# Graph attention on eight cores: three buffers of probabilities, scores three graphs ahead, key chunks earlier, all probabilities normalised by GpSimd

## The chip, the cores and the metric

The kernel runs on the eight cores of one Trainium2 chip. Each core computes eight of the 64 graphs, with the same program and no exchange between cores. The metric is the device time of the slowest core in microseconds (us), the median of several executions.

## The reference

x has 64 graphs of 128 nodes with 384 features; adj has 64 matrices of 128 x 128. Four layers follow one another, each preceded by a layer norm and a relu and added to x:

```python
h = relu(layernorm(x)); x = x + attention(h, adj + adj, L0)      # 12 heads of 32
h = relu(layernorm(x)); x = x + graph_convolution(h, adj, L1)
h = relu(layernorm(x)); x = x + two_convolutions(h, adj, L2)
h = relu(layernorm(x)); x = x + attention(h, adj, L3)

def attention(h, bias):
    q, k, v = h @ Wq.T, h @ Wk.T, h @ Wv.T + bv                  # split into heads
    a = q @ k.T * 384 ** -0.5 + bias                             # per head, 128 x 128
    a = softmax(where(row is all 0, -inf, a)), nan to 0
    return (a @ v) @ Wo.T + bo
```

A convolution takes a softmax of h @ h.T, masks it by adj, normalises it, and mixes three projections of h with its upper part, lower part and diagonal.

## The kernel before, in words

Each engine has its own queue, written out by hand; the order in a queue is the order of the calls, and semaphores join the queues. The kernel has five passes over the core's eight graphs: the first attention (graphs a = 0 to 7), three convolutions (24 steps c), and the late attention (a = 8 to 15). t is a % 8, and u counts the steps of all passes from 0 to 39. Matrix products in the projections are sums of three products of rounded high and low parts (lines 338 to 340), nine matmuls each.

**Banks.** TensorE writes to eight banks. Four hold the scores of one graph (`score_bank`), one the heads, one the output projection. Two (`pair_bank`) are shared in turn by the chunks of q and k (of four graphs at once), the values of one graph and the transposed probabilities. A table (`uses_of_pair`, L202) lists their uses in order; a use waits (`wait_free`, L368) until the use two before it has been copied out.

**A graph a in attention.** TensorE: `scores(a)` (L436, 24 small matmuls), after VectorE has read all scores of a - 1. VectorE, in three chunks of four heads: `add_bias` (L1071) writes the biased scores to `probs`, `find_abs` (L1085) their largest absolute value. ScalarE: `exponentials` (L717) with their row sums. VectorE: `invert_sums` (L1092). GpSimd: `normalise_probs` (L941), three chunks; for the last graph of an attention GpSimd does one and VectorE the other two (L1100). TensorE: `transpose_probs` (L465), copied to `probsT` by ScalarE (L726) or, for the pairs in `PROBS_BY_VECTOR`, by VectorE; then `weigh_values` (L476), the rounding of the heads on ScalarE (L733) and their split on VectorE (L1115), and in the next step `project_out` (L492) and `keep_y` (L1126).

`probs` has two buffers, taken by a % 2, so `add_bias` of a + 2 waits for the transposes of a. `attention_step(a)` on TensorE (L528) transposes a, makes the scores and values of a + 2 and projects the heads of a - 1. The q and k chunks of the second group of four graphs are made inside: q in `start_attention` (L505), k in steps 0 and 1, each copied by ScalarE (`keep_q`, L712) or VectorE (`keep_k`, L1062).

**Beside the steps.** Every weight is loaded by SP, rounded (`round_weight`, L698, ScalarE, in the steps given by `SPLIT_IN_STEP`) and its low part made by GpSimd (L917). From step 4 on the graphs are normalised for the first convolution: moments on VectorE (L1041), the deviation on GpSimd (`deviation_in_step`, L912) and `normalise` on ScalarE (L685); the first of them, graph 0, is transposed by `transpose_g(0)` (L575) on TensorE ahead of step 6, and `split_gT` (L963) follows on GpSimd. GpSimd also adds the output bias to x (`add_out_bias`, L935).

## Time and profile before

| | |
|---|---|
| median of 3 runs | 372.11 us (371.82 to 372.26) |
| profiled execution | 371.52 us; span of its slowest core 369.6 us |
| spans of the cores | 367.5 to 369.6 us |
| PE busy | 343.3 us, 93% |
| DVE busy | 268.7 us, 73% |
| ACT busy | 218.0 us, 59% |
| POOL busy | 175.6 us, 48% |

The profile is of one execution, and its tables are of the slowest core, core 3. PE is TensorE, PEld its weight loads, DVE VectorE, ACT ScalarE, POOL GpSimd. "Idle before" an instruction names the one that released it. Ends of matmuls are modelled, so that a busy time can run a little into the next instruction; the distance between two starts is the better measure of pace. PEclk is the share of full speed that TensorE's clock was granted.

### The profile page before, as it was taken

How to read it: one execution, taken by the hardware profiler on the slowest of the kernel's cores; microseconds unless marked ns; L12 is line 12 of the kernel's file. 1: busy time of each engine (PE TensorE's matmuls, PEld its weight loads, DVE VectorE, ACT ScalarE, POOL GpSimd, SP SyncE). 2: the span in 40 equal slices, each digit the busy share in tenths (PEclk: the TensorE clock that was granted, in tenths of full speed). 3: DMA queues.
4: the chain of work that ended last, by engine and by line, in shares of the span. 5: the costliest groups of instructions: out<-in, count | busy, mean ns of one | idle time of the engine just before them, and what ended most of it. 6: DMA issues, size and time to landing. Idle time of an engine off the chain costs nothing.

```text
span 369.5 us, 7604 instructions; the slowest of 8 cores (367.5 to 369.6 us)
## 1 busy us (share of the span) xinstructions
PE 343.3 (93%) x2496; PEld 296.1 (80%) x2496; DVE 268.7 (73%) x1074; ACT 218.0 (59%) x722; POOL 175.6 (48%) x250
## 2 busy tenths in 40 slices
PE   1798899999899999999999999999999997999985
PEld 1587688887788899898989988998988776888864
DVE  3738666889877887767666766777773496769994
ACT  3455876998543454645654433555444389959871
POOL 2131377586842547544554441476622207526562
PEclk9999989999999999999999999999999999999999
DMA  7962014220200044040018022005002000000101
GB/s 179 215 152 67 1 45 127 66 67 4 66 0 2 1 72 101 0 128 3 2 33 137 3 69 62 1 3 106 2 0 64 1 3 1 2 24 21 45 24 64
DMA packets 13078, 18.11 MB, mean 49 GB/s; under 512 B 880, under 2 KB 13040, under 8 KB 13040
## 3 DMA queue, kind: packets, MB, share of 16 engines
q1 hardware_dynamic: 12896, 17.44, 19.4%
q8 instruction: 20, 0.33, 0.4%
q14 instruction: 18, 0.15, 0.2%
q10 hardware_dynamic: 144, 0.20, 0.2%
HBM read 16.06 MB, written 1.57 MB: 48 GB/s over the span
## 4 chain that ended last, share of the span: by engine, by line
PE 74%; ACT 10%; DVE 9%; issue 2%; DMA 2%; POOL 1%; SPq 0%; POOLq 0%; DVEq 0%
PE bank L338 17%; PE bank L340 16%; PE bank L339 16%; ACT probs L722 6%; PE bank L594 5%; PE bank L472 4%; PE bank L609 4%; PE bank L607 4%; DVE probs L1079 3%; DMA weights<-weight 2%; PE bank L486 2%; PE bank L585 2%; PE bank L451 2%; DVE row_abs L1089 2%; ACT probsT L731 1%
## 5 line engine op out<-in xcount | busy, mean ns | idle before, releaser
L338 PE MATMUL bank<-weights_high,odd_high 128*128 128x384 f32 x240 | 91.0, 379 | 0.0
L339 PE MATMUL bank<-weights_low,odd_high 128*128 128x384 f32 x240 | 80.4, 335 | 0.0
L722 ACT ACTIVATE probs<-probs,neg_row_max 128x128 f32<-128x128 f32 x192 | 74.7, 399 | 6.0 <-DVE row_abs L1089 6.0
L946 POOL TENSOR_TENSOR probs<-probs,inv_kept 128x512 f32<-128x512 f32 x44 | 45.6, 1063 | 62.7 <-DVE inv_kept L1097 62.6
L340 PE MATMUL bank<-weights_high,odd_high 128*128 128x384 f32 x216 | 72.7, 336 | 0.0
L338 PEld LDWEIGHTS bank<-weights_high,odd_high 128*128 128x128 f32 x240 | 45.3, 189 | 3.2 <-issue 0.2
L339 PEld LDWEIGHTS bank<-weights_low,odd_high 128*128 128x128 f32 x240 | 45.3, 189 | 3.0
L1079 DVE CUSTOM_DVE_ANT_0 probs<-adj,bank 128x128 f32<-128x128 f32 x192 | 43.3, 281 | 3.5 <-PE bank L451 3.5
L340 PEld LDWEIGHTS bank<-weights_high,odd_high 128*128 128x128 f32 x216 | 40.5, 188 | 0.0
L1208 DVE TENSOR_TENSOR qT<-bank,vectors 128x384 f32<-128x384 f32 x48 | 26.6, 554 | 18.1 <-PE bank L340 18.1
L822 ACT ACTIVATE probsT<-bank,o_sum 128x384 f32<-128x384 f32 x24 | 13.9, 581 | 40.4 <-DVE bank L1256 40.4
L722 ACT ACTIVATION_READ_ACCUMULATOR probs<-probs,neg_row_max 128x1 f32 x192 | 37.7, 196 | 0.0
L472 PE MATMUL bank<-consts,probs 128*128 128x128 f32 x192 | 29.0, 286 | 4.9 <-POOL probs L946 1.9
L1089 DVE TENSOR_REDUCE row_abs<-probs 128x4 f32<-128x512 f32 x48 | 32.7, 683 | 1.1
L903 POOL TENSOR_TENSOR rstd<-var_eps,minus_half 128x1 f32<-128x1 f32 x32 | 17.6, 549 | 30.1 <-DVE var_eps L1039 28.2
L472 PEld LDWEIGHTS bank<-consts,probs 128*128 128x128 f32 x192 | 21.5, 144 | 11.0 <-issue 4.7
L965 POOL TENSOR_TENSOR odd_high<-qT,odd_high 128x384 fp32r<-128x384 f32 x24 | 24.2, 1009 | 9.4 <-ACT odd_high L810 9.4
L731 ACT COPY probsT<-bank 128x512 f32<-128x512 f32 x36 | 20.0, 585 | 14.6 <-PE bank L472 14.5
L930 POOL TENSOR_TENSOR weights_low<-weights,weights_high 128x384 fp32r<-128x384 f32 x27 | 27.0, 1016 | 0.0
L689 ACT ACTIVATE hs<-x,shift,rstd 128x384 f32<-128x384 f32 x32 | 22.5, 714 | 7.5 <-POOL shift L909 6.1
L970 POOL TENSOR_SCALAR o_var_eps<-o_squares,denom_eps 128x1 f32<-128x1 f32 x24 | 6.4, 265 | 41.1 <-ACT probsT L822 41.0
L814 ACT ACTIVATE neg_max_scaled<-neg_max 128x1 f32<-128x1 f32 x24 | 4.9, 203 | 30.8 <-DVE neg_max L1221 30.8
(107 smaller groups left out, 825.9 us busy)
## 6 DMA issues: line engine op xcount, KB each, us to landing
weights<-weight SPq DMA_DIRECT2D x17, 576.0 KB, 4.7
vectors<-vector SPq DMA_DIRECT2D x19, 192.0 KB, 8.3
x<-x_in SPq DMA_DIRECT2D x8, 192.0 KB, 8.1
y_out<-x SPq DMA_DIRECT2D x8, 192.0 KB, 2.0
adj<-adj_in SPq DMA_DIRECT2D x2, 256.0 KB, 11.2
consts<-consts_in ACTq DMA_DIRECT2D x1, 192.0 KB, 3.3
```

The source lines that it names most:

```text
L338: pe.matmul(to, left_high, right_high, start=c == 0, stop=False)
L339: pe.matmul(to, left_high, right_low, start=False, stop=False)
L340: return pe.matmul(to, left_low, right_high, start=False, stop=c == CHUNKS - 1)
L472: mm = pe.transpose(probsT_bank(a, m)[:, g * 128:(g + 1) * 128], probs[:, a % 2, m * PER_CHUNK + g], ident)
L722: ins = act.activation(probs[:, a % 2, h], probs[:, a % 2, h], ACT.Exp, scale=-1.0, bias=neg_row_max[:, a % 2, h:h + 1], accum_out=row_sum ...
L731: act.copy(flat(probsT[:, m]), probsT_bank(a, m)[:, :]).then_inc(probsT_kept_act, 1)
L930: ins = pool.tensor_tensor(weights_low[:, s, k], weights[:, i % RAW, k], weights_high[:, s, k].bitcast(F32), ALU.subtract)
L946: pool.tensor_tensor(probs[:, a % 2, at], probs[:, a % 2, at], inv_kept[:, a % 2, at].unsqueeze(2).to_broadcast([128, PER_CHUNK, NODES]), ...
L965: pool.tensor_tensor(flat(gT_low[:, c % 2]), flat(gT[:, c % 2]), flat(gT_high[:, c % 2]).bitcast(F32), ALU.subtract).then_inc(gT_split, 1)
L1079: ins = dve.tensor_tensor_reduce(out=probs[:, a % 2, h], in0=adj[:, a % GRAPHS], in1=score_bank[g][:, m * NODES:(m + 1) * NODES], scale=-B ...
L1089: dve.tensor_reduce(row_abs[:, a % 2, at], probs[:, a % 2, at], AX.X, ALU.max, apply_absolute_value=True).then_inc(abs_found, 1)
L1208: dve.tensor_tensor(to[:], from_bank[:, 0:FEATURES], vector(pass_of_conv(c), v), ALU.add).then_inc(kept, 1)
```

## The change

`probs` and the small row vectors get three buffers (`AHEAD`), indexed by a % 3, and `add_bias(a)` waits for the transposes of a - 3. `values` goes from six buffers to three. On TensorE the first key chunk of the second group and the scores of the third graph go to the opening; the other two key chunks and the scores of the fourth graph to step 0, and from step 1 on each step makes the scores of a + 3. ScalarE, VectorE and GpSimd are ordered to match. GpSimd normalises all three chunks of every graph. VectorE copies three sets of transposed probabilities in each attention, not six. Weight 6 is rounded and split in step 5, not 3. The moments of graph 0 go from step 4 to the beginning of step 5, those of graph 1 from step 6 to step 5, with their deviations on GpSimd behind step 5's normalisation. No transfer is added or taken away.

The diff, without the places in which only `% 2` becomes `% AHEAD`:

```diff
 SLOTS, RAW = 6, 2
-SPLIT_IN_STEP = {0: 3, 1: 4, 2: 5, 3: 6, 9: 7, 11: 8, 13: 9, 17: 10, 19: 11, 21: 12, 25: 13, 26: 14, 28: 15, 32: 16}
+SPLIT_IN_STEP = {0: 3, 1: 4, 2: 5, 5: 6, 9: 7, 11: 8, 13: 9, 17: 10, 19: 11, 21: 12, 25: 13, 26: 14, 28: 15, 32: 16}
 VECTORS = 5
-PROBS_BY_VECTOR = ((5, 1), (6, 0), (6, 1), (6, 2), (7, 1), (7, 2))
-VALUES = 6
+PROBS_BY_VECTOR = ((5, 1), (6, 1), (7, 1))
+AHEAD, VALUES_AHEAD = 3, 2
+VALUES = 3
 def build(nc, x_in, adj_in, consts_in, weights_in, vectors_in, out):
...
     begin = ([("v", 0, 0), ("h", 1, 2), ("v", 1, 0)] if late else [("h", 1, 2), ("v", 0, 0), ("v", 1, 0)])
-    begin += [("q", 1, m) for m in range(CHUNKS)]
+    begin += [("q", 1, m) for m in range(CHUNKS)] + [("k", 1, 0)]
     steps = []
     for t in range(GRAPHS):
         steps += [("t", t, m) for m in range(CHUNKS)]
-        if t + 2 < GRAPHS:
-            steps.append(("v", t + 2, 0))
-        steps += [("k", 1, m) for m in {0: (0,), 1: (1, 2)}.get(t, ())]
+        if t + VALUES_AHEAD < GRAPHS:
+            steps.append(("v", t + VALUES_AHEAD, 0))
+        if t == 0:
+            steps += [("k", 1, 1), ("k", 1, 2)]
     return first + begin + steps
...
     def transpose_probs(a, m):
-        if a % GRAPHS == GRAPHS - 1 and m > 0:
-            pe.wait_ge(last_probs_ready, (CHUNKS - 1) * (a // GRAPHS) + m)
-        else:
-            pe.wait_ge(probs_ready, CHUNKS * a + m + 1 - (CHUNKS - 1) * (a // GRAPHS))
+        pe.wait_ge(probs_ready, CHUNKS * a + m + 1)
         wait_free(a // GRAPHS, "t", a % GRAPHS, m)
...
             project_q(n, m)
+        project_k(n, 0)
+        scores(a0 + 2)
     def attention_step(a):
         t, n = a % GRAPHS, a // GROUP + 1
-        if t + 2 < GRAPHS:
+        if t + VALUES_AHEAD < GRAPHS:
             transpose_probs(a, 0)
-            scores(a + 2)
+            if 0 < t < GRAPHS - AHEAD:
+                scores(a + AHEAD)
             transpose_probs(a, 1)
             transpose_probs(a, 2)
             if t > 0:
                 project_out(a - 1)
-            project_v(a + 2)
-            if t == 1:
+            project_v(a + VALUES_AHEAD)
+            if t == 0:
                 project_k(n, 1)
+                scores(a + AHEAD)
+                project_k(n, 2)
             weigh_values(a, 0)
             weigh_values(a, 1)
             weigh_values(a, 2)
-            if t < 2:
-                project_k(n, 2 * t)
             return
...
             exponentials(a0, 2)
+            keep_q(n, 0)
             exponentials(a0 + 1, 0)
-            keep_q(n, 0)
         exponentials(a0 + 1, 1)
...
     def attention_step(u, a):
         t = a % GRAPHS
         keep_probsT(a, 0)
+        if t == 0:
+            keep_probsT(a, 1)
+            keep_probsT(a, 2)
+            exponentials(a + 2, 0)
+            exponentials(a + 2, 1)
+            if u in SPLIT_IN_STEP:
+                round_weight(SPLIT_IN_STEP[u])
+            exponentials(a + 2, 2)
+            exponentials(a + 3, 0)
+            return
+        round_headsT(a - 1)
+        if t + VALUES_AHEAD < GRAPHS:
+            exponentials(a + 2, 1)
+        keep_probsT(a, 1)
         if a == GRAPHS - 2:
             keep_gT(0)
-        if t + 2 < GRAPHS:
-            if t > 0:
-                round_headsT(a - 1)
-            if t + 3 == GRAPHS:
-                exponentials(a + 1, 1)
-                keep_probsT(a, 1)
-            if t > 0:
-                exponentials(a + 1, 2)
-            if t + 3 < GRAPHS:
-                keep_probsT(a, 1)
-            keep_probsT(a, 2)
-        elif t + 2 == GRAPHS:
-            exponentials(a + 1, 1)
-            exponentials(a + 1, 2)
+        keep_probsT(a, 2)
+        if t + VALUES_AHEAD < GRAPHS:
+            exponentials(a + 2, 2)
+        if t + AHEAD < GRAPHS:
+            exponentials(a + 3, 0)
         if u == FIRST_CONV - 1:
             conv_exponentials(0)
-        if t + 2 == GRAPHS:
-            round_headsT(a)
-        elif u < FIRST_CONV:
-            if t + 1 == GRAPHS:
-                normalise_of_step(u - 2)
+        if u < FIRST_CONV:
             normalise_of_step(u - 1)
+        if u in SPLIT_IN_STEP:
+            round_weight(SPLIT_IN_STEP[u])
         if a == LAST:
             round_last_headsT()
         elif t + 1 == GRAPHS:
-            round_headsT(a)
-        if u in SPLIT_IN_STEP:
-            round_weight(SPLIT_IN_STEP[u])
-        if t + 2 < GRAPHS:
-            exponentials(a + 2, 0)
-        if t + 4 < GRAPHS:
-            exponentials(a + 2, 1)
-        elif t + 3 == GRAPHS:
             round_headsT(a)
...
     def normalise_probs(a):
         pool.wait_ge(sums_guarded, a + 1)
-        for m in range(CHUNKS if a % GRAPHS < GRAPHS - 1 else 1):
+        for m in range(CHUNKS):
             at = slice(m * PER_CHUNK, (m + 1) * PER_CHUNK)
                                ALU.mult).then_inc(probs_ready, 1)
     def attention_step(u, a):
+        if a == GRAPHS - 2:
+            split_gT(0)
         if a % GRAPHS + 1 < GRAPHS:
             normalise_probs(a + 1)
         add_out_bias(a)
-        if a == GRAPHS - 3:
-            split_gT(0)
-        elif u < FIRST_CONV:
-            if a == GRAPHS - 2:
+        if GRAPHS - 3 <= u < FIRST_CONV:
+            if u == GRAPHS - 3:
                 deviation_in_step(u - 1)
...
     def add_bias(a, m):
         dve.wait_ge(scores_made, a + 1)
-        if a % GRAPHS >= 2:
-            dve.wait_ge(probsT_made, CHUNKS * (a - 2) + m + 1)
+        if a % GRAPHS >= AHEAD:
+            dve.wait_ge(probsT_made, CHUNKS * (a - AHEAD) + m + 1)
...
-    def normalise_probs(a):
-        dve.wait_ge(sums_guarded, a + 1)
-        for m in range(1, CHUNKS):
-            at = slice(m * PER_CHUNK, (m + 1) * PER_CHUNK)
-                              ALU.mult).then_inc(last_probs_ready, 1)
...
             keep_v(a0 + 1)
+            invert_sums(a0)
+            add_bias(a0 + 1, 0)
+            find_abs(a0 + 1, 0)
+            add_bias(a0 + 1, 1)
         else:
...
             keep_v(a0 + 1)
-        add_bias(a0 + 1, 0)
-        find_abs(a0 + 1, 0)
-        add_bias(a0 + 1, 1)
+            add_bias(a0 + 1, 0)
+            find_abs(a0 + 1, 0)
+            add_bias(a0 + 1, 1)
+            invert_sums(a0)
         find_abs(a0 + 1, 1)
         add_bias(a0 + 1, 2)
-        invert_sums(a0)
         find_abs(a0 + 1, 2)
+        keep_k(n, 0)
         invert_sums(a0 + 1)
+        for m in range(CHUNKS):
+            add_bias(a0 + 2, m)
+            find_abs(a0 + 2, m)
     def attention_step(u, a):
         t, n = a % GRAPHS, a // GROUP + 1
-        if t + 2 < GRAPHS:
-            if t > 1:
-                keep_y(a - 2)
-            if t > 0:
-                split_headsT(a - 1)
-            add_bias(a + 2, 0)
-            keep_probsT(a, 1)
-            find_abs(a + 2, 0)
-            add_bias(a + 2, 1)
-            if t > 0:
-                invert_sums(a + 1)
-            find_abs(a + 2, 1)
-            add_bias(a + 2, 2)
-            find_abs(a + 2, 2)
+        if t == 0:
             keep_v(a + 2)
-            if t == 1:
-                keep_k(n, 1)
-        else:
-            keep_probsT(a, 0)
-            split_headsT(a - 1)
+            keep_k(n, 1)
+            add_bias(a + 3, 0)
+            find_abs(a + 3, 0)
+            add_bias(a + 3, 1)
+            keep_k(n, 2)
+            find_abs(a + 3, 1)
+            add_bias(a + 3, 2)
+            find_abs(a + 3, 2)
+            return
+        if a == GRAPHS - 3:
+            moments_in_step(u - 1)
+        if t > 1:
             keep_y(a - 2)
-            keep_probsT(a, 1)
-            keep_probsT(a, 2)
-            if u == FIRST_CONV - 1:
-                conv_max(0)
-                attention_rows(0)
-            if t + 2 == GRAPHS:
-                invert_sums(a + 1)
-                normalise_probs(a + 1)
-        if u < FIRST_CONV and t != GRAPHS - 3:
-            if t == GRAPHS - 2:
-                moments_in_step(u - 1)
+        split_headsT(a - 1)
+        if t + 1 < GRAPHS:
+            invert_sums(a + 1)
+        keep_probsT(a, 1)
+        if t + AHEAD < GRAPHS:
+            for m in range(CHUNKS):
+                add_bias(a + AHEAD, m)
+                find_abs(a + AHEAD, m)
+        if t + VALUES_AHEAD < GRAPHS:
+            keep_v(a + VALUES_AHEAD)
+        if u == FIRST_CONV - 1:
+            conv_max(0)
+            attention_rows(0)
+        if GRAPHS - 3 <= u < FIRST_CONV:
             moments_in_step(u)
-        if t < 2:
-            keep_k(n, 2 * t)
     BL, BR, BS, GAMMA, BETA = range(5)
```

## Rows read from the trace of the kernel before

**Rows 1.** The cores: span from first to last instruction, mean granted TensorE clock.

```profile
core 0: 367.9 us, clock 1.000
...
core 3: 369.6 us, clock 0.995
```

**Rows 2.** 46 to 50 us, cores 0, 3: PE, PEld, DVE, ACT, POOL busy; clock.

```profile
46.00:50.00 4.00, 3.80 (x42) 3.02 (x41) 3.90 (x25) 3.71 (x12) 4.00 (x5) 1.00 0.02 4
...
46.00:50.00 4.00, 3.90 (x16) 3.71 (x17) 3.93 (x27) 2.96 (x7) 3.89 (x5) 0.57 0.01 4
```

**Rows 3.** Busy time by stretch, slowest core, columns as in rows 2.

```profile
64.08:85.48 21.40, 20.02 (x235) 17.04 (x234) 18.34 (x96) 20.00 (x78) 15.56 (x13) 1.00 0.28 69
85.48:93.20 7.72, 6.72 (x82) 5.73 (x79) 7.57 (x39) 7.03 (x29) 4.75 (x7) 1.00 0.06 8
93.20:103.25 10.05, 9.03 (x76) 7.10 (x76) 9.10 (x24) 5.09 (x21) 7.98 (x11) 1.00 0.17 57
334.25:340.74 6.49, 6.49 (x83) 5.71 (x79) 5.86 (x33) 6.17 (x27) 3.61 (x5) 1.00 0.08 30
353.72:363.57 9.85, 7.76 (x70) 6.13 (x66) 8.92 (x19) 4.80 (x21) 6.95 (x7) 1.00 0.11 40
```

**Rows 4.** TensorE in order of time, opening of the first attention: start, us, line, shapes.

```profile
44.18 0.66 PE L472 MATMUL bank<-consts,probs 128*128 128x128 f32 x4 [1.34 <-POOL probs L946]
```

**Rows 5.** ScalarE in order of time: a q copy, and a graph normalised for the convolution.

```profile
43.36 0.57 ACT L710 ACTIVATE qT<-bank 128x512 f32<-128x512 f32 x1
...
90.59 0.71 ACT L689 ACTIVATE hs<-x,shift,rstd 128x384 f32<-128x384 f32 x1
```

**Rows 6.** TensorE in order of time, late attention: opening, then a middle step.

```profile
306.56 0.50 PE L338 MATMUL bank<-odd_high,weights_high 128*128 128x512 f32 x1 [1.47 <-ACT qT L710]
...
308.75 0.60 PE L472 MATMUL bank<-consts,probs 128*128 128x128 f32 x4
...
341.33 0.95 PE L451 MATMUL bank<-kT,qT 32*128 32x128 f32 x24
342.21 1.09 PE L472 MATMUL bank<-consts,probs 128*128 128x128 f32 x8
```

**Rows 7.** VectorE in order of time: biases, maximum, next biases; a key copy.

```profile
46.07 0.27 DVE L1079 CUSTOM_DVE_ANT_0 probs<-adj,bank 128x128 f32<-128x128 f32 x1
...
47.01 0.69 DVE L1089 TENSOR_REDUCE row_abs<-probs 128x4 f32<-128x512 f32 x1
47.62 0.28 DVE L1079 CUSTOM_DVE_ANT_0 probs<-adj,bank 128x128 f32<-128x128 f32 x1
...
64.28 0.69 DVE L1064 COPY kT<-bank 128x512 f32<-128x512 f32 x1 [2.37 <-PE bank L340]
```

**Rows 8.** ScalarE's pieces of the chain, in order of time: start, us.

```profile
65.69 1.54 ACT probs L722 x8
67.22 0.96 ACT probsT L731 x2
68.18 1.05 ACT weights_high L701
```

**Rows 9.** GpSimd in order of time.

```profile
50.19 2.67 POOL L920 TENSOR_TENSOR weights_low<-weights,weights_high 128x1152 fp32r<-128x1152 f32 x1
...
88.00 0.56 POOL L903 TENSOR_TENSOR rstd<-var_eps,minus_half 128x1 f32<-128x1 f32 x1
...
91.71 3.04 POOL L946 TENSOR_TENSOR probs<-probs,inv_kept 128x512 f32<-128x512 f32 x3 [2.89 <-DVE inv_kept L1097]
94.71 1.00 POOL L939 TENSOR_TENSOR x<-x,vectors 128x384 f32<-128x384 f32 x1
...
98.25 1.55 POOL L946 TENSOR_TENSOR probs<-probs,inv_kept 128x512 f32<-128x512 f32 x1 [1.56 <-DVE inv_kept L1097]
```

**Rows 10.** VectorE by line, 64.08 to 103 us: count, busy us, mean ns.

```profile
L1104 DVE TENSOR_TENSOR probs<-probs,inv_kept 128x512 f32<-128x512 f32 x2 | 2.1, 1110 | 0.0
```

**Rows 11.** Transfers by line: queue, count, KB each, us to landing (the page).

```profile
weights<-weight SPq DMA_DIRECT2D x17, 576.0 KB, 4.7
```

40 lines of the change are left out of this document (19 added, 21 removed).

## The prediction, made before the changed kernel was run

> **What bounds the kernel now.** I read the cores first, then stretches cut at the steps of attention, then each engine in order of time. The slowest core takes 1.7 us more than core 0 [rows 1]. The reason is one stretch: from 46 to 50 us its TensorE has a granted clock of 0.57, falling to the lower level (1.2 of 2.4 GHz), while core 0 keeps 1.00 [rows 2]. Both had waited alike just before it.
>
> In a middle step of the late attention TensorE is busy 6.49 of 6.49 us, VectorE 5.86 and ScalarE 6.17: TensorE is full and nothing can be gained there. In the first attention three such steps take 21.40 us, of which ScalarE is busy 20.0: its queue, which also rounds a weight in each, runs back to back there (65.69, 67.22, 68.18 end to start) and sets the pace [rows 3, 8]. And at the ends of both attentions TensorE is idle: 10.05 us with 9.03 busy, 9.85 us with 7.76 busy [rows 3]. So the TensorE work is fixed, and the question is only which of its idle stretches shrink and which new ones open. I move each engine's queue into the new order by hand and give the times at which TensorE passes the marks. Ahead of a mark the new order has done one more set of scores (0.88 us: from 341.33 to 342.21 [rows 6]), which I take off again.
>
> **Units.** TensorE: a chunk of q or k 2.1 us (306.56 to 308.75), four transposes 0.6 or 0.5; from the end of a step's transposes to the next step 3.9 (342.21 to the step's end at 347.23, less 1.1 for two sets of transposes) [rows 3, 6]. VectorE: four biases 0.94, their maximum 0.61, so 1.55 a chunk and 4.65 a graph; a key copy, as long as the maximum (0.69 busy), 0.61 too [rows 7]. ScalarE: four exponentials 1.54, a copy of transposed probabilities 0.48, rounding a weight 1.05 [rows 8]. GpSimd: a graph normalised 3.04, the output bias 1.00, a deviation 0.75 (0.56 and its shift), a whole weight split 2.67 [rows 9].
>
> **Opening of the first attention.** Today TensorE waits 1.34 us until 44.18 for the first transposes [rows 4]. The new order puts a key chunk there. But that chunk needs the bank of the second q chunk, which ScalarE copies from 43.36 to 43.9 [rows 5], and with the inverse of the first sums now ahead of the second graph's biases this comes 0.3 later. So the chunk starts near 44.3: the wait stays (1.6 us) and only its name changes. Scores of graph 2 then cost nothing extra. In step 0 TensorE issues key chunk, scores of graph 3, key chunk, weighing, transposes, and then wants the scores of graph 4, whose banks must be free. VectorE has to do two chunks of 1.55, a bias set of 0.94 and a key copy of 0.61 = 4.65 us after scores of graph 3; TensorE has 2.05 for the key chunk, 0.8 for weighing and 0.6 for transposes, 3.4 us of work. New wait: 1.2 us. It replaces three small ones, 1.0 together. At step 2 the new order is 0.4 late.
>
> **Steps 2 to 4, first attention.** ScalarE limits them. The exponentials are spread further ahead, and the rounding of the sixth weight leaves step 3 for step 5, 1.05 us less in the full stretch. By its queue (6.44 without a weight, 7.49 with one) the three steps take 20.05 us instead of 21.40 [rows 3]: 1.35 won.
>
> **Step 5.** No scores are left to cover it. The second transposes need the bank of graph 6's values, copied last in VectorE's step. Between two splits of heads VectorE now has inverse, three chunks, values, moments, residual and split, 7.3 us (7.57 busy for about the same list [rows 3]); TensorE has 5.5. I count 1.8 us of waits in two places. Then the first transposes of the convolution need graph 0 normalised. Today GpSimd finds its deviation at 88.00 and ScalarE writes it at 90.59 [rows 5, 9]. In the new order the moments move from step 4 to 5, and GpSimd has normalisation and bias ahead: 3.04 + 1.00 + 0.75, plus 0.7 on ScalarE, 5.5 us after the inverse, which itself ends 0.35 after the split of heads that lets TensorE's 3.9 us begin: 2.0 us of wait. Together 3.9 + 1.5 for transposes and the convolution's three + 1.8 + 2.0 and restarts make 9.7 us. Today it is 7.72 to the convolution's transposes [rows 3], and with 0.4 for these and without 0.88 of scores 7.2: 2.5 lost.
>
> **Steps 6 and 7.** Today they hold 1.0 us of idle. GpSimd normalises all three chunks (3.04), from 98.2 on by my order (after the sixth weight, 2.67, and the split of the first graph), instead of one chunk of 1.55 beside VectorE's two of 1.11 [rows 9, 10]. The last chunk is ready at 101.2, just ahead of its use. VectorE is freed of 2.1 us. Won: 1.0. The first attention in all: +0.4 - 1.35 + 2.5 - 1.0 = 0.5 us later.
>
> Here a rule can be weighed. GpSimd's chunk of 1.55 beside VectorE's normalising stands against 1.01 for one of three in 3.04 [rows 9]. The Trainium skill (SBUF — State Buffer, "Who interferes with whom") says that a VectorE instruction with both inputs in SBUF and a reading GpSimd block each other wholly. By that rule today's two lots stand one after the other, 3.2 us, and 3.04 on GpSimd alone is ready 0.2 sooner; by the row they overlap, with a delay of 0.5 us, and the last chunk is ready 0.8 later than from VectorE's 2.2. I take the row; TensorE wants that chunk only then, so either way the sum stays.
>
> **Late attention.** The q copy now goes ahead of an exponential set: the wait of 1.47 until 306.56 [rows 6] goes, and comes back as 1.45 ahead of the key chunk, which needs the next q copy at 308.4. Three small waits behind it go (1.1 together), the 1.2 for graph 4's scores comes. With restarts saved I get 0.4 won (bounds: 0.2 lost, 0.7 won). Steps 2 to 4 stay at 6.49. Step 5 waits 0.6 for the values: 0.5 lost, no moments or GpSimd chain here. Steps 6 and 7 shrink most: the exponentials of the last graph are long done, so its inverse no longer waits for them, and VectorE's 2.1 us of normalising and a copy go; TensorE then goes through 6.9 us of work with 1.0 of idle, against 9.85. I take 1.85 (bounds 1.0 and 2.1, the second being all idle there [rows 3]). In all 1.75 us won.
>
> **Hidden edits.** Values in three buffers instead of six: a copy meets only a graph weighed a step earlier. The sixth weight's split comes 14 us later, and with it the eighth weight's load on SP, wanted only in the third step of the convolutions or after. Were that cover gone, a load of 4.7 us would stand on the path [rows 11]. GpSimd's 2 us more lie beside TensorE.
>
> **Sum.** 0.5 - 1.75 = -1.25 us. Profiled: 371.52 us (369.6 span and 1.9 around it) becomes 370.3. The median shown is 0.6 above it, 372.11: I forecast 370.8. Its own bounds are 369.8 and 371.9: the opening and the tail's bounds, plus or minus 0.6 for step 5.
>
> **Rivals.** (a) The queues do as above and the clock no longer falls. A clock of 0.57 over 4.0 us is 1.7 us lost at most [rows 2], and the ScalarE-bound steps behind give a part back: I take 1.2. For it: TensorE's wait is now followed by dense key matmuls, and core 0 waited alike and never fell. Against it: the wait is as long. 369.6 us, chance 0.20.
>
> (b) Slower: the clock falls at new waits too, of 1.2 us at graph 4's scores and 2.0 ahead of the convolution, each followed by small transposes. At 1.2 us a time, two falls on one core turn -1.25 into +1.2: 373.3. It decides from the second new fall. For it: a wait of only 1.34 led to one on this core; against it: the late attention waits 1.47 and keeps its clock. Chance 0.12. The Trainium skill (TensorE: Matmul & The Clock Gate, "A second HAM failure mode: psum-queue depth-cycling") has small idles between groups of matmuls make the clock go up and down; the trace agrees on one core and not on the other [rows 2].
>
> (c) VectorE sets the pace. In steps 2 to 4 of the late attention its values copy ends 7.7 us after the step's begin by my order, wanted at 7.96: 0.3 of slack. If TensorE then has to wait for that copy in each step, the steps follow VectorE's 7.7 at worst and take the 7.13 us of a ScalarE-bound step (21.40 by 3 [rows 3]) at best: three times 0.64 to 1.2 us, 1.9 to 3.6 lost. I take 2.3, near the better end since VectorE's busy time of 5.86 leaves it room: 373.1. It decides from 7.15 us a step, where 2.0 lost stand against 1.25 won. Chance 0.10.
>
> (d) The tail's gain does not come, since heads and residuals wait on VectorE anyway: 1.2 less, 372.0. Chance 0.16. The forecast keeps 0.42.
>
> **Chances.** A measurement here can tell about 0.2%, 0.75 us. Faster: most of the forecast (0.35), (a) whole, a little of (d): 0.57. Same: the rest of the forecast and most of (d): 0.21. Slower: (b), (c): 0.22. The range 369.2 to 373.0 holds all but the ends of (a), (b) and (c).
>
> **What would show it.** Right: the wait near 43 us stays and is ScalarE's q copy before a key matmul; a wait of 1 us or more on VectorE's biases ahead of the scores of step 1, in both attentions; about 2 us for the normalised graph (L689) ahead of the convolution's first transposes; the late steps at 6.49; the last two steps near 8 us; no normalising on VectorE. Wrong: late steps above 6.8, a clock below 1 at other places, or a tail of more than 9 us.

## The result, and the profile of the changed kernel

The changed kernel takes 375.45 us (median of 4 runs, 374.74 to 376.02), the kernel before 371.99 in the same call: a ratio of 1.0096, interval 1.0078 to 1.0115. It is 3.5 us slower, where 1.25 us faster was forecast, and outside the range.

The page of the changed kernel: its span, the busy time of TensorE, the granted clock in 40 slices.

```profile
span 372.6 us, 7598 instructions; the slowest of 8 cores (370.9 to 372.6 us)
...
PE 343.6 (92%) x2496; PEld 295.9 (79%) x2496; DVE 264.8 (71%) x1064; ACT 221.9 (60%) x728; POOL 178.4 (48%) x254
...
PEclk9999999999899999999999999999999999999999
```

The fall of the clock stands at another place than in the kernel before: not at 46 to 50 us [rows 2] but at 94 to 100, and on core 2. So two slowest cores are not a clean comparison. Core 0 has a clock of 1.00 throughout in both. Below are its stretches, kernel before first: from TensorE's wait for the first values to step 2, steps 2 to 4, step 5 to the convolution's wait for VectorE's diagonal; then, late, from the first graph's scores to step 2, steps 2 to 5, and to the last output projection.

```profile
34.82:62.37 27.55, 25.62 (x226) 20.62 (x227) 19.56 (x102) 22.29 (x91) 15.37 (x13) 1.00 0.32 41
62.37:83.77 21.40, 20.02 (x236) 17.02 (x234) 18.34 (x96) 19.99 (x78) 15.60 (x13) 1.00 0.36 79
83.77:116.17 32.40, 29.58 (x253) 24.90 (x250) 27.21 (x103) 18.58 (x66) 17.45 (x25) 1.00 0.07 20
292.11:325.75 33.64, 31.39 (x280) 25.87 (x281) 24.64 (x124) 25.80 (x105) 14.69 (x15) 1.00 0.01 1
325.75:352.20 26.45, 25.99 (x314) 22.80 (x312) 24.80 (x127) 24.00 (x103) 13.09 (x14) 1.00 0.09 33
352.20:364.64 12.44, 10.05 (x99) 8.23 (x99) 10.07 (x23) 5.37 (x24) 6.81 (x6) 1.00 0.13 47
```

The changed kernel, same core, same stretches (length, busy time of PE, PEld, DVE, ACT, POOL, clock, DMA):

```profile
34.94:64.23 29.29, 26.48 (x249) 21.19 (x250) 23.67 (x129) 24.80 (x107) 13.76 (x12) 1.00 0.15 33
64.23:85.69 21.46, 20.02 (x238) 17.30 (x235) 20.65 (x96) 21.01 (x85) 17.15 (x14) 1.00 0.47 89
85.69:119.62 33.93, 28.59 (x230) 24.18 (x226) 19.99 (x73) 16.91 (x49) 18.64 (x26) 1.00 0.06 18
295.66:330.74 35.08, 32.36 (x303) 26.36 (x303) 29.02 (x151) 29.23 (x121) 14.76 (x15) 1.00 0.01 2
330.74:356.84 26.10, 25.39 (x293) 22.21 (x289) 22.42 (x105) 24.10 (x103) 15.88 (x16) 1.00 0.09 32
356.84:368.62 11.78, 10.06 (x102) 8.29 (x99) 4.80 (x12) 3.81 (x9) 5.11 (x6) 1.00 0.14 51
```

The first attention is 3.33 us longer (1.74 + 0.06 + 1.53), the late one 0.43 (1.44 - 0.35 - 0.66). Both openings carry 0.9 to 1.0 us of TensorE work more, one set of scores, which comes off again later, and 0.9 and 0.5 us more idle beyond it. On the slowest cores the clock adds its part: the same stretch on core 2 and core 0, from the convolution's first transposes to step 7's second, is

```profile
94.38:104.72 10.34, 9.68 (x72) 8.11 (x72) 3.69 (x10) 4.65 (x9) 9.25 (x10) 0.83 0.18 59
...
94.76:104.03 9.27, 8.27 (x71) 6.74 (x72) 3.62 (x10) 4.54 (x9) 8.19 (x9) 1.00 0.22 65
```

The waits of TensorE in the changed kernel, core 2, in order of time:

```profile
43.49 0.50 PE L341 MATMUL bank<-odd_high,weights_high 128*128 128x512 f32 x1 [1.41 <-ACT qT L714]
...
57.96 0.50 PE L454 MATMUL bank<-kT,qT 32*128 32x128 f32 x8 [1.06 <-DVE neg_row_max L1078]
...
78.97 0.95 PE L454 MATMUL bank<-kT,qT 32*128 32x128 f32 x24 [0.37 <-DVE neg_row_max L1078]
...
80.25 0.52 PE L472 MATMUL bank<-consts,probs 128*128 128x128 f32 x3 [0.33 <-DVE values L1067]
...
86.66 1.06 PE L472 MATMUL bank<-consts,probs 128*128 128x128 f32 x8 [0.71 <-DVE values L1067]
...
88.53 0.42 PE L341 MATMUL bank<-weights_high,headsT_high 128*128 128x384 f32 x1 [0.80 <-DVE headsT_low L1108]
...
94.38 0.55 PE L589 MATMUL bank<-consts,hs 128*128 128x128 f32 x3 [1.66 <-ACT hs L693]
```

The wait of 1.34 us [rows 4] kept its place and changed its name, as forecast; the 1.06, the 0.71 and 0.80, and the 1.66 are new. And one thing nobody had asked for. VectorE and GpSimd in step 2, same core:

```profile
66.09 0.22 DVE L1094 RECIPROCAL inv_sum<-row_sum 128x12 f32<-128x12 f32 x1
66.34 1.15 DVE L1096 SCALAR_TENSOR_TENSOR inv_kept<-row_abs,inv_sum 128x12 f32<-128x12 f32 x1
67.41 0.27 DVE L1078 CUSTOM_DVE_ANT_0 probs<-adj,bank 128x128 f32<-128x128 f32 x1
```

```profile
64.81 2.66 POOL L919 TENSOR_TENSOR weights_low<-weights,weights_high 128x1152 fp32r<-128x1152 f32 x1 [1.38 <-ACT weights_high L705]
...
67.57 1.04 POOL L945 TENSOR_TENSOR probs<-probs,inv_kept 128x512 f32<-128x512 f32 x1
```

The guard of the inverse sums (L1096), 128 x 12 elements and 0.17 us long where nothing else runs, takes 1.15 us here. It ends at 67.49, and GpSimd's weight split at 64.81 + 2.66 = 67.47. It happens again in step 3 (73.84, 1.14 us, split ending at 74.96) and step 6 (97.13, 0.98). The Trainium skill (SBUF — State Buffer, "Who interferes with whom") says that a VectorE instruction with two SBUF inputs and a GpSimd instruction that reads SBUF exclude each other for the whole instruction; the trace agrees: only the guard, whose two inputs lie in SBUF, is stalled, not the reciprocal ahead of it (one input), nor the biases behind it, which run beside GpSimd's normalising (one of their inputs lies in a bank).

### The profile page after: what moved, and what is told of

The parts are those of the page before. It is cut to its first block, busy times and chain, and to the rows that moved or that the text cites. A ratio compares the mean times of both kernels' runs of the same rounds, so it can differ in the third digit from the quotient of the medians.

```text
span 372.6 us, 7598 instructions; the slowest of 8 cores (370.9 to 372.6 us)
## 1 busy us (share of the span) xinstructions
PE 343.6 (92%) x2496; PEld 295.9 (79%) x2496; DVE 264.8 (71%) x1064; ACT 221.9 (60%) x728; POOL 178.4 (48%) x254
## 3 DMA queue, kind: packets, MB, share of 16 engines
HBM read 16.06 MB, written 1.57 MB: 47 GB/s over the span
## 4 chain that ended last, share of the span: by engine, by line
PE 66%; DVE 13%; ACT 10%; issue 5%; POOL 3%; DMA 2%; SPq 0%; DVEq 0%; POOLq 0%
PE bank L341 16%; PE bank L343 15%; PE bank L342 15%; ACT probs L726 6%; DVE probs L1078 5%; PE bank L598 5%; PE bank L613 4%; PE bank L611 4%; POOL probs L945 2%; PE bank L589 2%; PE bank L472 2%; DMA weights<-weight 2%; ACT probsT L735 2%; DVE row_abs L1088 2%; PE bank L454 1%
## 5 line engine op out<-in xcount | busy, mean ns | idle before, releaser
L945 POOL TENSOR_TENSOR probs<-probs,inv_kept 128x512 f32<-128x512 f32 x48 | 48.6, 1042 | 54.2 <-DVE inv_kept L1096 54.0
L735 ACT COPY probsT<-bank 128x512 f32<-128x512 f32 x42 | 23.6, 587 | 18.7 <-PE bank L472 18.3
L472 PE MATMUL bank<-consts,probs 128*128 128x128 f32 x192 | 28.1, 283 | 4.1 <-DVE values L1067 2.1
L919 POOL TENSOR_TENSOR weights_low<-weights,weights_high 128x1152 fp32r<-128x1152 f32 x6 | 16.0, 2665 | 13.7 <-ACT weights_high L705 13.7
```

The source lines that it names most:

```text
L472: mm = pe.transpose(probsT_bank(a, m)[:, g * 128:(g + 1) * 128], probs[:, a % AHEAD, m * PER_CHUNK + g], ident)
L735: act.copy(flat(probsT[:, m]), probsT_bank(a, m)[:, :]).then_inc(probsT_kept_act, 1)
L945: pool.tensor_tensor(probs[:, a % AHEAD, at], probs[:, a % AHEAD, at], inv_kept[:, a % AHEAD, at].unsqueeze(2).to_broadcast([128, PER_CHUN ...
```

## The experiments

In all tables, "undisturbed" is the median span of the core executions with a granted clock of at least 0.999, and "clock low" counts the others: one fall to the lower of the two levels gives a mean of 0.995, and 0.997 or 0.998 is not such a fall. The spans of core 0 or 1 are given for the first attention (81.35 us before, 84.68 changed) and the late one (72.53 and 72.96), as in the result: from the values' wait to the convolution's wait, and from the scores to the last output projection. The metric follows the slowest of eight cores: in the runs of each kernel it lies 2.0 to 2.2 us above the slowest core's span.

**Which attention.** One attention in the old order, the other in the new:

```diff
+OLD = (0,)        # h1: first attention old, late new; (1,) in h2
-                project_k(n, 0)
-                scores(a0 + 2)
+                if a0 // GRAPHS not in OLD:
+                    project_k(n, 0)
+                    scores(a0 + 2)
...
```

> The first attention in the order of before, the late one in the new order (three buffers of probabilities and six of values throughout). Theory: nearly all of the 3.5 us was lost in the first attention, since in the changed profile the late one takes only 0.5 us more from its first scores to its last output projection: 372.0 to 373.0 us, between 0 and 1.0 above before. The forecast on record had the late attention 1.75 faster: 370.2. Rival: each attention loses half, 373.7.

> The other half: the first attention in the new order, the late one in that of before. Theory: 2.5 to 3.5 us above before, with the 1.1 us guard instructions of VectorE beside the weight splits, the 1.7 us wait for the normalised graph and about the same clock as the changed kernel. Rival, each loses half: 1.7 above. The two halves should add up to the whole if nothing passes between them.

First old: ratio 1.0011 (1.0002 to 1.002), attentions 81.40 and 72.98 us. Late old: 1.0083 (1.007 to 1.0096), 84.72 and 72.60. The ratios are those of the theory. Nearly the whole loss is the first attention's, and the late attention, which should have brought 1.75 us, brings none: it costs 0.4 by itself.

**The lock.** Inverse and guard moved behind the first chunk's biases and maximum, where the split has ended:

```diff
-                if t + 1 < GRAPHS:
+                if GRAPHS - AHEAD <= t < GRAPHS - 1:
                     invert_sums(a + 1)
...
                         find_abs(a + AHEAD, m)
+                        if m == 0:
+                            invert_sums(a + 1)
```

> The changed kernel with VectorE's inverse of the sums behind the first chunk's biases and maximum, in place of ahead of them, in steps 1 to 4. Theory, a lock between VectorE and GpSimd: in the changed kernel the guard (two inputs in SBUF) takes 1.15 and 1.14 us in steps 2 and 3, ending as GpSimd's weight split ends, 0.17 elsewhere; moved by 1.55 us it misses the split, takes 0.17 again, the waits of 0.37 and 0.33 for biases and values go, and 1.0 to 1.8 us are won. Rival, ScalarE is full in those steps anyway (7.50 of 7.50 busy): the guard takes 0.17 but the steps stay at 7.4 and under 0.4 us is won.

And the split itself in three instructions, with the guard left in place:

```diff
-                pool.tensor_tensor(flat(weights_low[:, s]), ...
+                for c in range(CHUNKS):
+                    ins = pool.tensor_tensor(weights_low[:, s, c], ...
```

> Only GpSimd's weight split is done as three instructions of a third each. Theory (a guard of VectorE with both inputs in SBUF waits until GpSimd's running instruction ends): the guards at steps 2, 3 and before the convolution end with a third of the split, so they take between 0.17 and 1.0 us, 0.5 us on average in place of 0.98 to 1.15; the time falls by 0.3 to 1.4 us to 373.6 to 374.7 us, ratio 1.005 to 1.008. Rival (GpSimd's traffic slows VectorE in general, or the guard waits for a semaphore that the split delays): the guards stay at 1.0 to 1.2 us and the time at 375.0 us.

Ratios 1.0055 (1.0042 to 1.0068) and 1.0093 (1.0063 to 1.0123), first attention 83.87 and 84.01 us in place of 84.68. By the metric the split in thirds gains nothing that can be told from the changed kernel's 1.0096, and lies outside the 1.005 to 1.008 expected; the 0.67 us is the trace's. With the split in thirds, VectorE's guard and GpSimd's three thirds in step 2, core 1:

```profile
66.08 0.46 DVE L1098 SCALAR_TENSOR_TENSOR inv_kept<-row_abs,inv_sum 128x12 f32<-128x12 f32 x1
```

```profile
64.54 2.94 POOL L920 TENSOR_TENSOR weights_low<-weights,weights_high 128x384 fp32r<-128x384 f32 x3 [1.39 <-ACT weights_high L705]
```

The guard ends at 66.54 and the second of the three thirds, at two thirds of 2.94 us, at 64.54 + 1.96 = 66.50. It falls from 1.15 to 0.46 us though GpSimd's split has become longer (2.94): the length of GpSimd's single instruction decides, which bandwidth would not do. A semaphore would not either: only the last third increments one, and the guard waits for VectorE's own reciprocal alone (L1094, L1095). Moved past the split it takes

```profile
66.97 0.17 DVE L1096 SCALAR_TENSOR_TENSOR inv_kept<-row_abs,inv_sum 128x12 f32<-128x12 f32 x1
```

The lock costs 0.7 to 0.8 us, and not in the steps where it strikes. Below, steps 2, 3 and 4, core 0: the changed kernel, then the one with both edits (this one and the next).

```profile
64.23:70.86 6.63, 6.63 (x83) 5.75 (x79) 6.14 (x24) 6.63 (x26) 5.54 (x4) 1.00 1.00 114
70.86:78.33 7.47, 6.29 (x70) 5.49 (x70) 7.28 (x33) 7.47 (x30) 6.63 (x6) 1.00 0.40 133
78.33:85.69 7.36, 7.10 (x102) 6.05 (x91) 7.22 (x41) 6.91 (x31) 4.98 (x6) 1.00 0.06 21
```

```profile
64.23:70.85 6.62, 6.62 (x83) 5.74 (x79) 5.91 (x32) 6.62 (x26) 6.13 (x6) 1.00 0.68 123
70.85:78.36 7.51, 6.88 (x83) 5.73 (x79) 6.38 (x34) 7.51 (x30) 6.67 (x6) 1.00 0.32 107
78.36:84.88 6.52, 6.52 (x83) 5.74 (x79) 6.37 (x34) 6.52 (x29) 4.00 (x5) 1.00 0.12 44
```

Step 3 has the same length with the lock and without: ScalarE is busy all of it, 7.47 of 7.47 and 7.51 of 7.51. The 1.9 us that VectorE lost in steps 2 and 3 make it late in step 4 (7.22 busy of 7.36), and there TensorE waits for it.

**The normalised graph.** Graph 0's moments and deviation back in step 4, and then both edits together:

```diff
-                if a == GRAPHS - 3:
-                    moments_in_step(u - 1)
...
-                if GRAPHS - 3 <= u < FIRST_CONV:
+                if GRAPHS - 4 <= u < FIRST_CONV:
                     moments_in_step(u)
```

> The changed kernel with moments and deviation of the first graph of the convolution back in step 4 (those of the second stay in step 5). Theory: the wait of 1.66 us for the normalised graph ahead of the convolution's first transposes goes, and the clock that falls behind it on some cores with it: 1.7 to 2.9 us won. Rival: VectorE, with 0.93 us more in step 4, only shifts the wait to the values and heads of step 5 (0.71 and 0.80 today), and less than 0.9 is won.

> Inverses behind the first chunk's biases and moments of graph 0 in step 4, both. Theory (the two costs are separate: a guard stalled by GpSimd's weight split in steps 1 and 2, and a normalised graph that is late before the convolution): the gains of the two edits alone, 1.5 us and 2.6 us over the slower kernel, add up, 371.3 us, ratio 0.998 to 1.000, guards at 0.17 us in steps 1 to 4, no wait of 1.6 us before the first normalised graph's transposes. Rival (they share a cause, or step 4 then becomes bound by VectorE, which has 0.99 us of stall and the moments' two instructions in it): 372.3 us or more, ratio 1.001 to 1.003, step 4 at 7.3 us.

Ratios 1.0028 (1.0017 to 1.004) and 1.0017 (1.0007 to 1.0027). The wait of 1.66 us is gone in both. The first attention takes 83.01 and 82.17 us: alone the edits win 1.67 and 0.81, together 2.51. On undisturbed cores they add up as the theory says; by the metric the second brought less than its 1.5 us (372.2 where 371.3 was expected). A part of that 1.5 was probably low clocks, which the edit of the moments takes away by itself (0 falls in 64 core executions, 9 in 32 of the changed kernel); no run separates the two.

**The keys of step 0.** With both edits, VectorE also keeps the third key chunk behind graph 3's biases:

```diff
                     add_bias(a + 3, 1)
+                    add_bias(a + 3, 2)
                     keep_k(n, 2)
                     find_abs(a + 3, 1)
-                    add_bias(a + 3, 2)
```

> As the run with both edits, and in step 0 VectorE keeps the third chunk of keys behind all biases of graph 3, in both attentions. Theory (TensorE's wait of 1.06 us for the next scores is the length of that 0.6 us of keys and of the absolute maxima ahead of the last bias): the wait falls to 0.3 to 0.5 us in both attentions and the time by 1.2 us below the run with both edits, 370.1 us, ratio 0.995 to 0.997. Rival (the wait moves: the keys' bank is then free too late for the next values, or the exponentials of graph 3 come later): waits of 0.5 to 1 us appear in step 1 and the time falls by under 0.4 us.

Ratio 0.9995 (0.9983 to 1.0007), and the same in a second call. The wait of 1.06 us becomes

```profile
57.76 0.95 PE L454 MATMUL bank<-kT,qT 32*128 32x128 f32 x24 [0.43 <-DVE kT L1061]
```

in both attentions. Of the 1.2 us expected 0.7 come. Late, the whole 0.6 us is won (72.96 to 72.37); in the first only 0.13 (82.17 to 82.04), as step 2, in which ScalarE is busy throughout, grows from 6.62 to 7.12.

**The last graph's normalising.** To the version with the keys last, `normalise_probs` on VectorE is given back for chunks 1 and 2 of the last graph:

```diff
                 keep_probsT(a, 1)
+                if t + 2 == GRAPHS:
+                    normalise_probs(a + 1)
```

> As the run with both edits and the keys last, and of each attention's last graph VectorE again normalises the second and third chunk and GpSimd only the first, as before. Theory (GpSimd has the three chunks ready long before TensorE asks for them, and the tail of 9.07 us is the chain of transposes, copies and heads): the last steps keep their length within 0.1 us, ratio within 0.001 of that run's 0.9995; VectorE's chunks at 1.0 to 1.1 us each beside GpSimd's one at 1.5 to 1.7. Rival (VectorE was what freed the step; its two chunks now hold back the copy or the split of heads in step 6): 0.5 to 1.9 us longer in the late attention, ratio 1.001 to 1.005.

Ratio 1.0009 (0.9994 to 1.0024), attentions 82.03 and 72.39 us, against 82.04 and 72.37. In the new order, who normalises the last graph changes nothing that TensorE sees: that part of the change is worth 0, not a part of 1.85. (In the old order it was not tried.)

**The weights' roundings.** Five kernels move only ScalarE's roundings (with GpSimd's splits). First the changed kernel with weight 6 back in step 3:

> Only the placing of the fourth weight split is undone: in step 3 again, not step 5. Theory (ScalarE is full in steps 2 and 3, 1.2 us of rounding more must show there; and GpSimd's split then starts in step 3, where it stalls the guard of step 4): steps 3 and 4 are 0.5 to 1.2 us longer together, the guard before the convolution is back at 0.17 us, guard of step 4 at 1.1 us; in all 375.0 to 376.0 us, ratio 1.009 to 1.012. Rival (the place in step 5 is what costs the 1.6 us wait before the convolution, by the stalled guard and the rounding ahead of the last exponentials): that wait falls below 0.7 us and the time to 374.0 us, ratio 1.005 to 1.007.

Ratio 1.0116 (1.0103 to 1.0129); first attention 85.81 us, 1.1 longer than changed. In step 5 TensorE waits 1.64 us for the values in place of 0.71, and the wait of 1.66 ahead of the convolution stays. Steps 3 and 4 grow by 0.2 together, where 0.5 to 1.2 was expected; the loss is in step 5. So the move to step 5 was a gain of about 1.1 us, and not the cause of the wait ahead of the convolution, as the rival has it.

```diff
-SPLIT_IN_STEP = {0: 3, 1: 4, 2: 5, 5: 6, ...      # keys last
+SPLIT_IN_STEP = {0: 3, 1: 4, 3: 5, 5: 6, ...      # g2
+SPLIT_IN_STEP = {0: 3, 1: 4, 4: 5, 6: 6, ...      # g3
-SPLIT_IN_STEP = {0: 3, 1: 4, 2: 5, 3: 6, ...      # before
+SPLIT_IN_STEP = {0: 3, 1: 4, 4: 5, 5: 6, ...      # b1
+SPLIT_IN_STEP = {0: 3, 1: 4, 3: 5, 4: 6, ...      # b2
```

> As the run with both edits and the keys last, and weight 5 is rounded and split in the fourth step (t = 3), not the third. Theory (the rounding of 1.2 us at the end of step 2 is what makes the following step 7.5 us): the long step moves from step 3 to step 4 and no more, or shrinks by up to 0.7 us since step 4 has room; 0 to 0.7 us won, ratio 0.9975 to 0.9995. Rival (VectorE's chain sets step 3): step 3 stays at 7.4 to 7.5 us, ratio 0.9995 to 1.001.

> As the run with both edits and the keys last, and weight 5 goes to the fifth step (t = 4), weight 6 to the seventh (t = 6). Theory (two roundings in neighbouring steps 4 and 5 caused the waits of 1.31 and 1.36 us for copies of probabilities in step 5): with weight 6 out of step 5 the wait of 1.36 us goes, that of 1.31 us stays or shrinks; steps 2 to 4 20.1 us; 0 to 1 us better than that run, ratio 0.997 to 1.000. Rival (one rounding in step 4 is enough to delay step 5's copies on ScalarE): both waits stay, ratio 1.001 to 1.004, and over a fifth of the cores show a lower clock.

> The kernel before, with weight 5 moved from the third to the fifth step and weight 6 from the fourth to the sixth, nothing else. Theory (there too ScalarE and VectorE, not TensorE, set the length of steps 2 to 4, and 2.3 us of rounding lie in them): steps 2 to 4 fall from 21.4 to 20.0 to 20.6 us, and step 5, which has room on ScalarE, takes the two roundings: 0.5 to 1.3 us won, ratio 0.9965 to 0.999. Rival (VectorE's chain sets the steps there, or the rounding in step 5 delays the normalised graph that the convolution waits for): no gain or a loss, ratio 1.000 to 1.004.

> The kernel before, with weight 5 in the fourth step (t = 3) and weight 6 in the fifth (t = 4), nothing else. Theory (ScalarE's rounding sets the steps; no step gets two): steps 2 to 4 together 20.3 to 20.8 us in place of 21.4, and no new wait of 1.34 us in the last steps; ratio 0.996 to 0.9985. Rival (the rounding is only moved to the step that the convolution's first normalised graph hangs on): steps 2 to 4 shorter by 0.7 us and step 5 longer by as much, ratio 0.999 to 1.001.

| kernel | ratio (interval) | steps 2 to 4 | first attention | undisturbed | clock low |
|---|---|---|---|---|---|
| before (call of g2, g3, b2) | 1 | 21.40 | 81.35 | 367.5 | 59 of 264 |
| keys last | 0.9995 (0.9983, 1.0007) | 21.14 | 82.04 | 368.2 | 3 of 88 |
| g2 | 0.9991 (0.9979, 1.0003) | 21.12 | 81.98 | 368.3 | 0 of 96 |
| g3 | 1.0031 (1.0015, 1.0047) | 20.17 | 82.69 | 369.1 | 1 of 72 |
| b1 | 0.9986 (0.9972, 0.9999) | 19.83 | 80.91 | 367.4 | 41 of 88 |
| b2 | 0.9994 (0.9982, 1.0007) | 20.79 | 80.73 | 367.1 | 25 of 88 |

Each ratio is against the kernel before in its own call (b1's call: 118 of 208 clocks low). Steps and attentions are of core 0, in b1 and b2 core 1. Of the 41 low clocks of b1, 25 are falls (0.995 or less).

Of steps 3 and 4, one that follows a rounding is 7.5 us (in g2 now step 4, and in b2) and one that follows none 6.5, in both orders (7.09 and 7.49 in the kernel before, where both follow one), and in the long ones of the new order ScalarE is busy all of the time: it is the limit. b1 and b2 save 1.57 and 0.61 us in steps 2 to 4, and their first attentions are 0.4 and 0.6 us shorter; by the metric b2 ties, where 0.996 to 0.9985 was expected, and b1's interval only just leaves out 1. What a moved rounding wins can be paid elsewhere: g3 waits 0.71 + 0.39 + 1.24 us in step 5, b1 1.33 in step 7.

In g3 the wait that was to go (1.24) stayed, so neither theory nor rival had it whole. It is the lock again, as f3 below bears out. VectorE's guard and GpSimd's split of weight 5 in step 5, core 0:

```profile
86.72 2.38 DVE L1094 SCALAR_TENSOR_TENSOR inv_kept<-row_abs,inv_sum 128x12 f32<-128x12 f32 x1
```

```profile
86.41 2.66 POOL L919 TENSOR_TENSOR weights_low<-weights,weights_high 128x1152 fp32r<-128x1152 f32 x1
```

The split ends at 89.07 and the guard at 89.10. The copy of probabilities that TensorE waits for (L1102) stands right behind the guard in VectorE's queue.

**Values earlier, and the clock.** In step t = 4 of the version with the keys last, `keep_v` ahead of the third chunk's biases instead of behind (f1); a further kernel adds weight 5 in step 4 (f2), and a third to that the splits in thirds (f3).

```diff
                         find_abs(a + AHEAD, m)
+                        if m == 1 and t + AHEAD == GRAPHS - 1:
+                            keep_v(a + VALUES_AHEAD)
...
-                if t + VALUES_AHEAD < GRAPHS:
+                if t + VALUES_AHEAD < GRAPHS and t + AHEAD != GRAPHS - 1:
                     keep_v(a + VALUES_AHEAD)
```

> As the run with both edits and the keys last, and in the fifth step (t = 4) VectorE keeps the values of graph 6 ahead of the third chunk of biases of graph 7 instead of behind it. Theory (TensorE's wait of 0.71 us for values in step 5 is VectorE's third chunk of biases and its absolute maxima ahead of the values, in both attentions): that wait falls to 0 to 0.1 us in both; 0.7 us is won in the late attention, and 0 to 0.7 us in the first, where the wait of 0.80 us for the heads follows it and may take the gain; 369.8 to 370.5 us, ratio 0.995 to 0.9975. Rival (the values' bank is not what holds the transposes; the exponentials or the heads are): waits of the same length stand at the same places for another reason, ratio 0.999 to 1.000.

> As the run before it, and weight 5 is rounded and split in the fifth step (t = 4), not the third. Theory (ScalarE sets the pace in steps 2 and 3 of the first attention, and the 1.2 us of rounding in step 2 is what makes step 3 7.5 us long; step 4 is at TensorE's length and has room): step 3 falls from 7.5 to 6.5 to 6.8 us and step 4 stays below 7.0; 0.6 to 0.9 us is won, 369.2 to 370.0 us, ratio 0.993 to 0.996. Rival (step 4 with moments, normalising and a rounding is then as full as step 3 was): step 4 and 5 grow by what step 3 loses, ratio within 0.001 of the run before it.

> As the run before it, and GpSimd's whole weight splits are done in thirds. Theory: the guards that are left behind a split (step 6 of the first attention, 1.67 us, and step 5 if a split of weight 5 lies there) fall to at most 1.0 us, and since the guard there is not on TensorE's path the time stays, within 0.1 per cent of the run before it. Rival (the stalled guard delays the normalised probabilities of graph 7 and so the last steps): 0.3 to 1 us are won.

They ran at 1.0041 (1.0026 to 1.0056), 1.004 (1.0019 to 1.006) and 1.0069 (1.0039 to 1.01): all slower than the version that they start from. In f1 the waits of 0.71 and 0.80 had merged into a single one of 1.38 for the heads, and half of its core executions showed a low clock (28 of 56). f2's step 5 waits 1.31 and 1.36 us for copies of probabilities, and its guard there takes 2.50 us. In f3, with the splits in thirds, the guard takes 0.85 and the wait of 1.36 is gone, but one of 1.63 us for GpSimd's split of graph 0 has come in step 6; the time was to stay within 0.1% of f2's and is 0.3% above, with intervals that overlap.

These runs were on another chip, on which the kernel before too had more low clocks (118 of 208). Most of the surplus is not the fall that this document follows. 66 of the 118, and 9 of f1's 28, have a mean of 0.997 or 0.998: in f1's trace the clock of cores 0 to 3 is 0.81 to 0.87 from 26 to 30 us, ahead of the stretches compared here, and in the kernel before the cores with such a mean have a median span of 367.6 to 367.9 us, hardly more than undisturbed ones (367.5). Falls proper, a mean of 0.995 or less, are 52 of 208 there, about as on the other chips, and 19 of 56 in f1. So the version with the keys last and f1 once more, on one chip:

> The run with both edits and the keys last, once more. Theory (its longest wait ahead of the convolution is 0.80 us, too short for the clock to fall on any chip): under one core in ten shows a clock below 0.999, undisturbed cores 0.6 to 0.8 us above those of the kernel before, ratio 0.998 to 1.0005. Rival (the chip decides): the share of such cores follows that of the kernel before.

> The run with the values ahead of the last biases, once more, on the same chip as the run beside it. Theory (its single wait of 1.38 us for the heads in step 5 makes the clock fall): over three cores in ten below 0.999 where the other has under one in ten, the time 1 to 2 us above it, ratio 1.002 to 1.005, undisturbed cores within 0.4 us of the other's. Rival (the earlier difference was the chip's): the two have the same share of low clocks, and the ratio is within 0.001 of the other's.

Keys last: 0.9995 (0.9983 to 1.0007), 1 of 72 core executions with a low clock. Values earlier: 1.001 (0.9996 to 1.0025), 17 of 88. That wait on its core 2, where the clock fell; then the stretch around it, from step 5's second transposes to the convolution's, on core 2 and on core 0:

```profile
86.79 0.42 PE L341 MATMUL bank<-weights_high,headsT_high 128*128 128x384 f32 x1 [1.38 <-DVE headsT_low L1106]
```

```profile
84.78:92.45 7.67, 6.29 (x46) 5.63 (x47) 3.38 (x12) 5.43 (x20) 5.00 (x7) 0.78 0.00 1
```

```profile
86.16:92.30 6.14, 4.76 (x46) 4.10 (x47) 3.38 (x12) 5.44 (x20) 4.86 (x7) 1.00 0.00 1
```

The same 46 matmul records take 6.29 us at 0.78 and 4.76 at 1.00: 1.53 us. In both traced cores that fell (2 and 6) the fall begins behind the single wait of 1.38 us, and 17 of 88 against 1 of 72 is a clear difference: falls come with the one long wait that do not come with 0.71 and 0.80. But they were two in ten, not the expected three, and the time was only 0.15% above, not 0.2% or more, with intervals that overlap. Undisturbed cores differ by as much (368.8 against 368.3 us), so the falls' share in the metric is not shown. The earlier gap of 0.46% is mostly gone on one chip; what made it there stays open. The gain of 0.7 us expected of the edit came in neither attention (82.23 and 72.46 us): in the first the wait for the heads took it.

## Why the prediction was wrong, step by step

| step of the prediction (plain marks, us) | forecast | core 0 | what it was |
|---|---|---|---|
| opening, first (0.4, and 0.88 of scores) | +1.3 | +1.74 | size |
| steps 2 to 4, first | -1.35 | +0.06 | **missed** |
| step 5 to the convolution's transposes | +1.6 | +1.35 | right |
| steps 6 and 7, first | -1.0 | +0.18 | **missed** |
| late opening (-0.4, and 0.88 of scores) | +0.5 | +1.44 | **missed** |
| late steps 2 to 5 | -0.4 | -0.35 | right in sum |
| late tail | -1.85 | -0.66 | size |
| sum | -1.2 | +3.8 | |

(Step 5 splits at 91.49 us before and 94.76 changed: 7.72 and 9.07.)

- **Steps 2 to 4, first attention** failed twice. VectorE was treated as having room; the guard, moved into the time of GpSimd's split, stalls it by 1.9 us and costs 0.8 in step 4 (84.68 to 83.87 when moved). The rule stood in the prediction, but was applied to the one place where both engines normalise, and not to the guard, which the change moves. The other 0.6: "By its queue (6.44 without a weight, 7.49 with one) the three steps take 20.05 us". These terms add up to 7.49 + 6.44 + 6.44 = 20.37, so 0.3 stands on no term; and TensorE, not ScalarE, is the floor of the steps without a rounding. Without the lock they take 6.62 + 7.51 + 6.52 = 20.65.
- **Steps 6 and 7** expected 1.0 us from GpSimd's normalising. The run that gives VectorE its two chunks back shows 0 for that part. The idle there is copies and heads, 0.33 and 0.35 us at a time, and stays. The rule was also weighed wrongly. The prediction takes 1.11 us as what a chunk costs VectorE, gets 3.2 us for one lot after the other, and concludes from the shorter row that the lots overlap. But 1.11 is a mean of two that already holds a stall. Singly, kernel before, core 3:

```profile
98.20 0.69 DVE L1104 TENSOR_TENSOR probs<-probs,inv_kept 128x512 f32<-128x512 f32 x1
...
98.81 1.53 DVE L1104 TENSOR_TENSOR probs<-probs,inv_kept 128x512 f32<-128x512 f32 x1
```

  GpSimd's chunk lies between them, 98.25 to 99.80 [rows 9]. Chunk after chunk, VectorE to 98.89, GpSimd 0.9 to 1.0 us more, VectorE 0.5 more: the engines take turns, and row and rule agree. It cost nothing only because TensorE did not wait for these chunks.
- **Late attention.** The named waits came nearly as forecast: 1.2 for 1.45 ahead of the keys, 1.06 for 1.2, 0.71 for 0.6. Their sum did not bring 0.4. "With restarts saved" is the term that failed: it stands for 0.5 us won, and instead the idle of the opening grew from 2.25 to 2.72. In the tail the forecast has 6.9 us of work and 1.0 of idle. From the first transposes of step 6 to the last weighing, the stretch that was 9.84 us, the changed kernel takes 9.08 (356.84 to 365.92), of which TensorE is busy 7.72, and waits four times for 0.33 to 0.35. That is 0.8 more work and 0.4 more idle than forecast, it crosses the 9 us that the prediction named as a sign of being wrong, and it is nearly rival (d) in size, though the waits are copies and heads. The new order was added up from bare unit times, with little of the 0.33 us that each hand-over takes, and set against marks read from the trace of the old one, where all of it is included. (This last is read from the sums; no run tested it.) That is 1.0 and 1.2 us in favour of the change. Rival (c) did not come: the late steps 2 to 4 take 6.52 to 6.53 us.
- **Step 5** and the waits named for it were right in mechanism and place: 0.71 + 0.80 for 1.8, 1.66 for 2.0, which moving the moments back takes away (1.67 us).
- **The clock.** The forecast let it fall as before. Rival (a) came, and (b) by half, with one new fall on a core and not the two that it needs; that the time lies beyond (b)'s 373.3 us is not its doing: the fall of 46 us is gone on all eight profiled cores, and on core 2 a new one follows the wait of 1.66 us; over all runs 9 of 32 core executions had a low clock. It costs core 2 1.06 us (25.92 against 24.86 from those transposes to the convolution's wait). On slowest cores the opening therefore looks only 0.5 us longer, close to the forecast of 0.4, by cancellation: 1.74 lost, 1.2 of clock given back.
- **Hidden edits.** Three buffers of values cost nothing that was seen: h2 has six, and its first attention is 84.72 us against 84.68. The later sixth weight won about 1.1 us.

The version with both edits and the keys last is the new order without its faults, and still 0.7 us longer on undisturbed cores (368.2 against 367.5). It ties since the clock of the kernel before falls on a fifth or more of its cores, and among them is nearly always the slowest of eight (107 of 123 executions); the new one has 4 low clocks in 160. Such cores have a median span of 369.2 us against 367.5. Not all of that 1.7 is the fall's: in the profiled execution it costs the first attention 1.1 to 1.2 us (82.41 to 82.55 against 81.32 to 81.40), and the same three cores come to the values' wait later than the others (35.1 to 35.3 us against 34.2 to 34.8). A kernel that beats both clearly was not found: b1 at 0.9986 comes nearest, 0.14%. Left open: why the opening's wait of 1.34 us brings the clock down and the new order's 1.41 at the same place does not (g2 has it, and no low clock in 96). What differs is what follows, small transposes or full key matmuls; no run changed only that.

## What to carry to other kernels

When a queue is put in a new order, check each VectorE instruction with two SBUF inputs, however small, against what GpSimd runs at its new time: a long GpSimd instruction turns 0.17 us into its own remaining length. Add the new and the old order up with the same units, hand-overs included, and compare these two sums, never a sum of units with a mark from a trace. Where the metric is the slowest of eight cores, compare cores with an undisturbed clock first, and then count how many are not: one wait of 1.38 us in place of 0.71 and 0.80 shortened nothing, and came with falls of the clock.
